# A decoder layer: fewer one-column passes, norms moved to VectorE, the last four tiles' MLP shared out, a new order

**Profile.** How to read it: one execution, slowest core, us unless ns; L and a number is a source line. 1 busy time by engine, 2 the same in 40 slices (tenths; PEclk the granted TensorE clock), 3 DMA queues, 4 the chain that set the end, 5 groups by cost and what they waited for, 6 DMA issues and landing times.

```text
span 294.0 us, 9501 instructions
## 1 busy us (share of the span) xinstructions
PE 273.0 (93%) x3805; PEld 219.9 (75%) x3825; DVE 248.5 (85%) x664; ACT 229.4 (78%) x501; POOL 130.6 (44%) x247
## 2 busy tenths in 40 slices
PE   6899868999999999999999998999999999998794
PEld 6777756887778778677778786887787778776573
DVE  1479997887999898699996797887899998999992
ACT  2477895897869986987969879699878799786543
POOL 7333445486472663342624436436425635233200
PEclk9999999999999999999999999999999999999999
DMA  6971001000000201100101010000001000000001
GB/s 217 407 327 38 20 1 38 2 20 20 20 20 9 85 2 38 36 3 20 36 24 36 20 38 3 19 21 18 2 3 38 3 19 1 20 19 5 18 20 36
DMA packets 8682, 12.66 MB, mean 43 GB/s; under 512 B 1088, under 2 KB 7232, under 8 KB 8384
## 3 DMA queue, kind: packets, MB, share of 16 engines
q1 hardware_dynamic: 7344, 10.10, 10.1%
q10 hardware_dynamic: 1296, 1.98, 1.9%
HBM read 9.97 MB, written 2.10 MB: 41 GB/s over the span
## 4 chain that ended last, share of the span: by engine, by line
PE 47%; DVE 22%; ACT 17%; DMA 6%; issue 4%; POOL 2%; ACTq 1%; POOLq 0%; SPq 0%; DVEq 0%
PE psum L672 13%; PE psum L678 11%; PE psum L684 6%; PE psum L726 6%; PE psum L700 4%; PE psum L718 4%; DMA ctx_sb<-in_ctxT 3%; DMA xin<-in_xs 2%; PE psum L710 2%; DVE negmax L1061 2%; ACT hT L591 1%; DVE hh L1198 1%; ACT hr L586 1%; DVE hh L1193 1%; DVE wgu_q L1044 1%
## 5 line engine op out<-in xcount | busy, mean ns | idle before, releaser
L726 PE MATMUL psum<-wgu_q,xqT 128*128 128x512 bf16 x108 | 27.7, 379 | 2.1 <-ACT xqT L570 1.0
L333 POOL TENSOR_TENSOR x1b<-x,vectors_sb 128x256 f32<-128x256 f32 x16 | 11.7, 729 | 30.6 <-DVE x L1088 24.1
L342 POOL TENSOR_SCALAR probB<-expB,hi_all 128x1024 f32<-128x1024 f32 x16 | 18.4, 1148 | 13.9 <-ACT expB L559 13.6
L1061 DVE TENSOR_REDUCE negmax<-psum 128x16 f32<-128x1024 f32 x16 | 19.5, 1219 | 4.3 <-PE psum L700 4.1
L591 ACT ACTIVATE hT<-psum 128x1024 bf16<-128x1024 int16 x16 | 16.4, 1025 | 7.1 <-PE psum L684 7.0
L586 ACT ACTIVATE hr<-hh,codedc,hsc 128x1024 f32<-128x1024 f32 x16 | 19.8, 1240 | 2.5 <-DVE hsc L1245 2.3
L684 PE MATMUL psum<-ident,probN 128*128 128x128 f32 x128 | 19.1, 279 | 2.8 <-POOL probN L315 1.4
L1078 DVE TENSOR_REDUCE sumA<-probA 128x16 f32<-128x1024 f32 x16 | 19.4, 1211 | 2.0 <-ACT probA L480 1.8
L718 PEld LDWEIGHTS psum<-vB,probB 128*64 128x64 f32 x512 | 16.3, 138 | 6.2 <-POOL probB L342 2.5
L726 PEld LDWEIGHTS psum<-wgu_q,xqT 128*128 128x128 bf16 x128 | 11.9, 98 | 11.2 <-ACT xqT L570 0.8
L309 POOL TENSOR_TENSOR probN<-probA,rsumA 128x512 f32<-128x512 f32 x16 | 16.7, 1045 | 7.7 <-DVE rsumA L1083 7.6
(11 more groups left out here) (154 smaller groups left out, 853.9 us busy)
## 6 DMA issues: line engine op xcount, KB each, us to landing
xin<-in_xs SPq DMA_DIRECT2D x16, 128.0 KB, 2.6
wgu_f<-in_wgu SPq DMA_DIRECT2D x1, 2048.0 KB, 14.2
out<-fin SPq DMA_DIRECT2D x16, 128.0 KB, 1.7
ctx_sb<-in_ctxT SPq DMA_DIRECT2D x13, 128.0 KB, 2.1
wdn_f<-in_wdn SPq DMA_DIRECT2D x1, 1024.0 KB, 15.7
vectors_sb<-in_vectors ACTq DMA_DIRECT2D x1, 514.5 KB, 9.4
wv<-in_wv ACTq DMA_DIRECT2D x2, 256.0 KB, 6.0
wk<-in_wk SPq DMA_DIRECT2D x2, 256.0 KB, 5.5
```

The costliest lines, as they stand in the source:

```text
L342: pool.tensor_scalar(probB(n)[:], expB(n)[:], hi_all[:, n:n + 1], E_LO, ALU.min, ALU.max)\
L726: last = pe.matmul(bank(k), x[:, c, :], wgu_q[:, c, f0:f0 + HALF], start=(c == 0), stop=(c == CC - 1))
L1061: dve.tensor_reduce(negmax(n)[:].rearrange("p (r m) -> p r m", r=PC), score_rows(SC_A[n]), AX.X, ALU.max, negate=True)\
```

**Old kernel.**

| | us |
|---|---|
| median of runs | 294.84 |
| profiled execution: its time, its span | 295.86, 294.0 |
| busy: PE, DVE, ACT, POOL | 273.0, 248.5, 229.4, 130.6 |
| DVE 128x1 passes sx, sx2, hk, hd (L1173, L1183, L1225, L1250), mean ns | 193, 142, 200, 197 |
| DVE hmax of one half (L1203, L1218), mean ns | 677, 674 |
| DVE sumA, 128x16 from 128x1024 (L1078), mean ns | 1211 |
| DVE fin (L1257), mean ns | 474 |
| chain at the end: hr L586, transposes, hT L591, down matmuls, fin L1257, in all | 4.6 |

**Computes.**

```python
x = x + self_attention(layernorm(x))            # 16 heads of 16, causal
x = x + cross_attention(layernorm(x), ctx)      # its output is scaled and layer-normed (gamma, beta)
x = x + ffn(layernorm(x))

def ffn(x):                                     # 256 -> 2 x 1024 -> 256
    a, b = split(quant(x) @ ternary(w_gate_up).T)
    return quant(silu(a) * b) @ ternary(w_down).T

def quant(x):                                   # to 8 bits by the row's largest absolute value
    scale = 127 / max(max(abs(x), axis=-1), 1e-5)
    return clip(round(x * scale), -128, 127) / scale
```

**Patch.** The scaling of norms A and B becomes one VectorE operation, and their shift goes. sx goes; sx2, hk and hd move to GpSimd; hs1 is merged into hs2. The two maxima of the inner row's halves become one. For tiles 12 to 15 ScalarE makes xr, and h0 is done by GpSimd from a copy that ScalarE makes of the PSUM bank. For tiles 12 to 14 ScalarE scales the down projection and GpSimd adds x2. All banks, the order of every engine's list and the counts of hold_clock are new. `...` stands for what is left out.

```diff
 # GpSimd
-            def do_shiftA(n):
-                pool.tensor_scalar(shiftA(n)[:], mvA(n)[:, 0:1], rstdA(n)[:], -1.0, ALU.mult, ALU.mult)
-            def do_shiftB(n):
...
+            def do_sx2(n):
+                pool.wait_ge(sems["xclip_ready"], n + 1)
+                pool.tensor_scalar(sx2(n)[:], amax(n)[:, 1:2], wscale[:, 0:1], 0.5 / QMAX, ALU.mult, ALU.mult)
+            def do_h0_late(n):                      # tiles 12 to 15
+                pool.tensor_tensor(hh(n)[:, 0:HALF], hh(n)[:, 0:HALF], up_s(n)[:], ALU.mult)
+            def do_hk(n):
+                pool.tensor_scalar(hsc(n)[:, 0:1], sx2(n)[:], sx2(n)[:], 2.0, ALU.mult, ALU.mult)
+            def do_hd(n):
+                pool.tensor_scalar(hsc(n)[:, 3:4], hmax(n)[:, 1:2], wscale[:, 1:2], 1.0 / QMAX, ALU.mult, ALU.mult)
+            def do_fin_late(n):                     # tiles 12 to 14
+                pool.tensor_tensor(fin(n)[:], fin_s(n)[:], x2(n)[:], ALU.add)
 # ScalarE
-            def do_xnA(n):
-                act.activation(xnA(n)[:], xin(n)[:], ACT.Identity, bias=shiftA(n)[:], scale=rstdA(n)[:])
-            def do_xnB(n):
...
+            def do_xr_late(n):                      # tiles 12 to 15
+                act.activation(xrC(n)[:], xcC(n)[:], ACT.Identity, bias=codedc[:], scale=sx(n)[:, 1:2])
+            def do_up0_copied(n):                   # tiles 12 to 15
+                act.activation(up_s(n)[:], bank(UP_0[n][1]), ACT.Copy)
+            def do_fin_scaled(n):                   # tiles 12 to 14
+                act.activation(fin_s(n)[:], bank(DOWN[n], C), ACT.Identity, scale=hsc(n)[:, 3:4])
 # VectorE
+            def do_xnA(n):                          # xnB likewise, from x1, mvB and rstdB
+                dve.tensor_scalar(xnA(n)[:], xin(n)[:], mvA(n)[:, 0:1], rstdA(n)[:], ALU.subtract, ALU.mult)
-            def do_sx(n): ...
-            def do_sx2(n): ...
-            def do_hmax0(n): ...
-            def do_hmax1(n): ...
-            def do_hk(n): ...
-            def do_hs1(n): ...
-            def do_hd(n): ...
+            def do_hmax(n):
+                dve.tensor_reduce(hmax(n)[:, 0:1], hh(n)[:], AX.X, ALU.max, apply_absolute_value=True)
             def do_hs2(n):
-                dve.tensor_scalar(hmax(n)[:, 3:4], hmax(n)[:, 2:3], EPS, None, ALU.max)
+                dve.tensor_scalar(hmax(n)[:, 1:2], hmax(n)[:, 0:1], hsc(n)[:, 0:1], EPS, ALU.mult, ALU.max)
```

More of the change, by code:

```diff
@@ L42, in score_set @@
     return tuple(first + step * k for k in range(PC))
[L47 to L69, removed]
-BV_Y = 5
+def turns(*tiles):
+    return {tile: k + 1 for k, tile in enumerate(tiles)}
+XT_A = (0, 1, 3, 5, 5, 5, 4, 5, 1, 2, 4, 5, 6, 2, 5, 6)
+QK_1 = (0, 1, 3, 7, 5, 4, 6, 2, 1, 2, 5, 5, 7, 6, 1, 2)
+V_1 = (2, 2, 6, 6, 3, 3, 2, 7, 6, 5, 0, 6, 0, 1, 6, 6)
+SC_A = tuple(score_set(*k) for k in ((4, 1), (1, 1), (0, 1), (0, 1), (0, 1), (0, 1), (3, 1), (3, 1), (4, 1), (1, 1), (1, 1), (1, 1), (4, 1), (2, 1), (0, 1), (4, 1)))
@@ new lines @@
+PT_0 = (4, 4, 5, 0, 7, 2, 0, 2, 7, 1, 6, 2, 2, 4, 0, 0)
+PT_1 = (0, 7, 5, 2, 5, 7, 1, 1, 0, 6, 5, 6, 7, 5, 2, 0)
+PV_A = (0, 4, 5, 6, 0, 4, 2, 2, 6, 7, 3, 1, 7, 4, 3, 4)
+Y_A = (0, 4, 1, 6, 0, 2, 2, 3, 6, 7, 3, 7, 7, 6, 6, 0)
+XT_B = (4, 7, 4, 7, 3, 7, 2, 0, 6, 0, 6, 0, 2, 3, 0, 0)
+Q_2 = (6, 6, 4, 6, 5, 3, 2, 6, 0, 5, 0, 2, 4, 3, 0, 0)
+K_2 = (3, 4, 4, 4, 7, 1, 1, 0, 5, 6, 3, 7, 0, 1, 2, 7)
+V_2 = (1, 2, 0, 2, 0, 0, 6, 7, 0, 6, 6, 4, 2, 1, 2, 5)
+SC_B = tuple(score_set(*k) for k in ((0, 1), (0, 1), (3, 1), (3, 1), (3, 1), (1, 1), (1, 1), (1, 1), (0, 1), (4, 1), (0, 1), (0, 1), (4, 1), (4, 1), (1, 1), (1, 1)))
@@ new lines @@
+PV_B = (6, 4, 0, 0, 0, 0, 7, 4, 1, 1, 6, 6, 2, 1, 1, 2)
+OT_B = (1, 4, 1, 0, 0, 0, 7, 0, 1, 1, 5, 6, 2, 1, 6, 2)
+Y_B = (0, 4, 1, 4, 0, 0, 0, 0, 1, 1, 5, 4, 0, 1, 6, 6)
+XQT = (5, 2, 3, 1, 2, 6, 0, 2, 2, 7, 3, 0, 6, 2, 0, 7)
+UP_0 = ((0, 1), (1, 3), (4, 5), (1, 0), (7, 5), (6, 0), (4, 7), (2, 5), (0, 1), (4, 3), (4, 5), (1, 4), (6, 7), (0, 5), (2, 6), (6, 5))
+UP_1 = ((7, 5), (2, 7), (6, 7), (4, 5), (2, 3), (1, 2), (3, 1), (3, 4), (7, 5), (7, 5), (3, 2), (0, 5), (0, 5), (2, 6), (0, 5), (7, 2))
@@ new lines @@
+H_T = (1, 1, 7, 6, 0, 4, 3, 7, 2, 5, 1, 7, 7, 0, 5, 6)
+DOWN = (1, 7, 7, 7, 7, 4, 3, 7, 1, 2, 6, 7, 7, 0, 5, 6)
+W_SUM = 4
+BV_T = 0
+BV_Y = 5
+TURN_XR_READY = turns(0, 1, 2, 3, 4, 5, 6, 7, 8, 9, 10, 11)
+TURN_XR_LATE = turns(12, 13, 14, 15)
+TURN_UP0_COPIED = turns(12, 13, 14, 15)
+TURN_H0_LATE = turns(12, 13, 14, 15)
+TURN_H0_DONE = turns(0, 1, 2, 3, 4, 5, 6, 7, 8, 9, 10, 11)
+TURN_FIN_SCALED = turns(12, 13, 14)
+TURN_FIN_LATE = turns(12, 13, 14)
+TURN_FIN_READY = turns(0, 1, 2, 3, 4, 5, 6, 7, 8, 9, 10, 11, 15)
@@ L363, in do_rstdC @@
                     .then_inc(sems["rstdC"], 1)
+            def do_sx2(n):
+                pool.wait_ge(sems["xclip_ready"], n + 1)
+                pool.tensor_scalar(sx2(n)[:], amax(n)[:, 1:2], wscale[:, 0:1], 0.5 / QMAX, ALU.mult, ALU.mult)\
+                    .then_inc(sems["sx2_ready"], 1)
+            def do_h0_late(n):
+                if n in TURN_UP0_COPIED:
+                    pool.wait_ge(sems["up0_copied"], TURN_UP0_COPIED[n])
+                pool.wait_ge(sems["u0_done"], n + 1)
+                pool.tensor_tensor(hh(n)[:, 0:HALF], hh(n)[:, 0:HALF], up_s(n)[:], ALU.mult)\
+                    .then_inc(sems["h0_late"], 1)
@@ new lines, in do_hk @@
+            def do_hk(n):
+                if n >= 2:
+                    pool.wait_ge(sems["hs4_done"], n - 1)
+                pool.wait_ge(sems["sx2_ready"], n + 1)
+                pool.tensor_scalar(hsc(n)[:, 0:1], sx2(n)[:], sx2(n)[:], 2.0, ALU.mult, ALU.mult)
+            def do_hd(n):
+                pool.wait_ge(sems["hs2_done"], n + 1)
+                pool.tensor_scalar(hsc(n)[:, 3:4], hmax(n)[:, 1:2], wscale[:, 1:2], 1.0 / QMAX, ALU.mult, ALU.mult)\
+                    .then_inc(sems["hd_ready"], 1)
@@ L365, in _ @@
+            def do_fin_late(n):
+                if n in TURN_FIN_SCALED:
+                    pool.wait_ge(sems["fin_scaled"], TURN_FIN_SCALED[n])
+                landed(pool, out_stored, n - 2)
+                pool.tensor_tensor(fin(n)[:], fin_s(n)[:], x2(n)[:], ALU.add)\
+                    .then_inc(sems["fin_late"], 1)
+            second_ones()
+            do_vepsA(0); do_rstdA(0)
             first_zeros()
+            do_vepsA(1); do_rstdA(1)
             causal_mask()
-            do_vepsA(0); do_rstdA(0); do_shiftA(0)
@@ L566, in do_oTB @@
                     .then_inc(sems["oTB_ready"], 1)
+            def do_xr_late(n):
+                act.wait_ge(sems["xmul_ready"], n + 1)
+                act.activation(xrC(n)[:], xcC(n)[:], ACT.Identity, bias=codedc[:], scale=sx(n)[:, 1:2])\
+                    .then_inc(sems["xr_late"], 1)
             def do_xqT(n):
@@ L836, in do_xq_t @@
             def do_xq_t(n):
-                pe.wait_ge(sems["xr_ready"], n + 1)
+                if n in TURN_XR_READY:
+                    pe.wait_ge(sems["xr_ready"], TURN_XR_READY[n])
+                if n in TURN_XR_LATE:
+                    pe.wait_ge(sems["xr_late"], TURN_XR_LATE[n])
                 transposes(bank16(XQT[n], C), codes(xrC(n)), CC, identb)\
@@ L876, in _ @@
             project(bank(BV_Y, C), bvT, w_sb["wo2"]).then_inc(s_bvw, 1)
+            pe.wait_ge(sems["kT1_ready"], 2); do_p_t_0(0); do_k1(2); do_p_t_1(0)
+            hold_clock(11, 7)
+            do_pvA(0); pe.wait_ge(sems["kbd0_ready"], 3); do_scores(1); do_yA(0); do_v1(2); do_q1(3); do_k1(3)
+            pe.wait_ge(sems["sub1_done"], 2); do_scores(2)
+            pe.wait_ge(s_bors, 1)
+            do_xn_t_A(4)
             pe.wait_ge(s_wsum, 3)
@@ new lines, in _ @@
+            do_q1(7); do_xn_t_A(8); do_k1(7); pe.wait_ge(sems["expB_done"], 3); do_stB(3)
+            pe.wait_ge(sems["xnT_A_ready"], 9); do_h_t(0); pe.wait_ge(sems["x1_ready"], 5); do_pvB(2)
+            pe.wait_ge(sems["expB_done"], 4); do_scores(6); do_down(0); pe.wait_ge(sems["onB_ready"], 3)
+            do_pvB(3); pe.wait_ge(sems["kbd0_ready"], 8); do_p_t_0(5); pe.wait_ge(sems["fin_ready"], 1)
+            do_o_t_B(2); do_p_t_1(5); pe.wait_ge(sems["pT0_ready"], 6); do_xq_t(1)
+            pe.wait_ge(sems["sub1_done"], 7); do_xn_t_B(4); do_yB(2); do_up1(1); pe.wait_ge(sems["yD_ready"], 3)
@@ new lines, in _ @@
+            pe.wait_ge(sems["pT0_ready"], 7); do_v2(4); pe.wait_ge(sems["sub1_done"], 8); do_stB(4)
+            pe.wait_ge(sems["xnT_B_ready"], 6); do_down(1); do_p_t_1(6); pe.wait_ge(sems["expB_done"], 5)
+            do_q2(5); pe.wait_ge(sems["fin_ready"], 2); do_scores(8); do_pvB(4); do_pvA(6)
+            pe.wait_ge(sems["qbd01_ready"], 6); do_xq_t(2); do_p_t_1(7); do_yA(6); do_o_t_B(4)
+            pe.wait_ge(sems["sub1_done"], 9); do_up0(2); do_yB(4); pe.wait_ge(sems["x1_ready"], 7); do_p_t_0(7)
@@ new lines, in _ @@
+            do_xq_t(3); do_up1(2); do_pvA(7); pe.wait_ge(sems["yD_ready"], 5); do_up0(3)
+            pe.wait_ge(sems["oTA_ready"], 8); do_xn_t_B(6); do_up1(3); do_yA(7); do_q2(6)
```

(79 more changed lines are left out.)

646 lines of the change are left out of this document (298 added, 348 removed).

**Predicted.** The prediction took TensorE as the limit in the middle and VectorE at the end. From 294.8 us it subtracted 1 us for the middle and 4.5 us for the end: 289.3 us, range 284.5 to 294.0 us.

**After the run.** Run time went down by 1.7%.

| | before | after |
|---|---|---|
| median of 4 runs, us | 294.71 (294.43 to 295.10) | 289.89 (289.12 to 290.36) |
| ratio, 95% interval | | 0.9833 [0.9806, 0.986] |
| profiled execution: time, span, us | 295.86, 294.0 | 289.59, 287.5 |
| busy PE, PEld, DVE, ACT, POOL, us | 273.0, 219.9, 248.5, 229.4, 130.6 | 271.9, 222.7, 240.9, 217.4, 146.0 |

The kernel is 4.8 us (1.7%) faster by the medians (6.3 us by the two profiled executions). PEld is TensorE's loading of weights.

What follows compares the result with a forecast made beforehand.

Steps and rivals of the forecast that it cites:

- TensorE is nearly full in the middle: Middle, 180 to 210 us: TensorE busy 29.83 of 30 us, its own work stays, so only 1 us of time gained.
- The term of the end: Last four tiles: 10.5 us of work leaves VectorE, the limit there; somewhat under half shortens the path, 4.5 us.
- The prices from rows: VectorE, 16 tiles: one-column passes and merged maximum free 18.2 us; 32 norm passes at 0.382 us add 12.2 us.
- the middle's 6 us of freed time: Middle: VectorE gains some 6 us, from 18.2 us taken away and 12.2 us of norms added.
- The strongest other way: Middle, new order: sx2, hk, hd behind GpSimd passes, norms in VectorE's list; TensorE loses 0.4 us a tile, 297 us; slower 0.12.

**Why the number came out right and the place wrong.**

The kernel takes 289.89 us and the prediction said 289.3, but it put 1 us of the gain into the middle and 4.5 us into the end. The runs show the reverse. That the sum came out is luck: one term was too small and the other too large by about as much.

**The main cause.** The gain is made before 240 us, and it comes from the moved work and the new order as one piece: with VectorE's one-column passes and ScalarE's 32 norm scalings off the lists, in an order laid out for that, TensorE waits less for its operands. Between 60 and 240 us its weight loads waited 12.7 us for the other engines before and 8.5 us after. At 240 us it had 6.5 us more of weight loads behind it than in the kernel before, 3.0 of them from the first 60 us (unused clock-holding matmuls not counted). Neither half does it alone, as far as it was tried. The new order with all of the old work takes 305.77 us, 10.5 us more than before. In the old order the one-column passes alone, changed, take 301.35 us, 6.3 us more, and with the norms 306.73 us, 11.7 us more. In the new order the one-column passes put back cost 7.5 us and the norms 10.0 us, each more than the whole gain of 4.8. In the table, waits are those of weight loads for ScalarE, VectorE and GpSimd, longer than 0.15 us each, and the last column is the time after 240 us beyond the weight loads still to do then (again without the clock-holding ones), all in us:

| kernel | ratio to before | PEld busy, 60 to 240 us | waits, 60 to 240 us | beyond loads, from 240 us |
|---|---|---|---|---|
| before | 1 | 139.98 | 12.7 | 26.3 |
| after | 0.9833 | 143.49 | 8.5 | 26.4 |
| after, tail (xr, h0, fin of the last tiles) back on VectorE | 0.991 | 143.21 | 8.9 | 28.6 |
| after, weight setup back in one row | 0.9929 | 143.23 | 8.9 | 26.7 |
| after, one-column passes back | 1.0087 | 140.00 | 13.6 | 30.9 |
| after, norms back on ScalarE and GpSimd | 1.0174 | 137.73 | 17.3 | 29.6 |
| new order, all old work | 1.0369 | 137.20 | 18.0 | 34.6 |
| old order, one-column passes changed | 1.0202 | 138.22 | 14.2 | 29.7 |
| old order, these and norms changed | 1.0378 | 135.16 | 19.5 | 32.2 |

Where the moved one-column passes, the moved norms or the new order are missing, TensorE's progress in the middle is no better than before, at the same granted clock of 1.00 in that stretch, and its waits are longer. They name the engine that got the work: VectorE 7.2 us with the one-column passes back (2.8 in the kernel after), ScalarE 14.6 us with the norms back (4.8 in the kernel after). The tail and the setup act outside of the middle. The five slower kernels lose at the end as well, 3 to 8 us by the last column, so their prices are not those of the middle alone. How much of the 6.5 us belongs to the work and how much to the order has no answer here, since each has the other sign alone. The order here is the lists, the PSUM banks and the clock-holding matmuls together; none of the three was tried alone, and another place for the moved work in the old lists might lose less.

**The step that failed: "TensorE is nearly full in the middle".** The prediction read that from TensorE's 29.83 busy microseconds of 30 between 180 and 210 us, and so counted 1 us for 6 us less on VectorE and 32 scalings less on ScalarE. Matmul records overlap, and the profile models their ends, so their busy time closes over short waits: from 60 to 240 us of the kernel before, matmuls waited 3.5 us by their records, and weight loads 12.7. Weight loads were busy 23.98 us of the 30, four fifths. From 60 to 240 us matmuls went from 175.09 to 176.94 us busy of 180, loads from 139.98 to 143.49. The Trainium skill, in its page "Perfetto Trace Analysis", section "Identifying the Most-Contended Engine", says that matmul busy time judges badly how close TensorE is to its limit, because matmuls are pipelined, and names the busy share of weight loads, beside the share of peak arithmetic, as what to use instead. This trace agrees on the loads: they were at 78% before and rose to 80% after, where 97% and 98% of matmul time seemed to leave no room.

**The term of the end was too large.** From 10.5 us of VectorE work taken out of the last four tiles the prediction counted somewhat under half, 4.5 us. Putting xr, h0 and fin back there costs 1.8 us (291.64 us in the execution at full clock) to 2.3 us (by the ratios). What was taken away did come off VectorE, which falls from 9.59 to 6.62 busy microseconds between 270 and 280 us; but the last tile's way from x2 to hr became 3.2 us longer: some 1.2 us from x2 to xr, 1.3 us from xr, now on ScalarE, to the first u, and 0.6 us from there to hr, with h0 on GpSimd. The end as a whole gave nothing: from 240 us on both kernels take 26.3 and 26.4 us beyond their real weight loads. With the tail back on VectorE that is 28.6 us, so the tail's 2 us pay for what the rest of the change loses there.

**The prices from rows were too high, and too low.** 18.2 us were to leave VectorE by its one-column passes and the second maximum. That is over all 16 tiles, and 4.6 us of it were counted again in the end's 10.5, so that the middle's 6 us of freed time were too many from the start. Put back, these passes' records add up to 18.0 us (less the passes that they replace), yet VectorE is busy only 12.5 us longer: records of successive passes overlap, by 57 ns a pass over the 96 of them. In the kernel before, all VectorE records add up to 289.7 us in 248.5 us of busy time. The new norm passes, taken as 0.382 us, are 0.468 and 0.462, 14.9 us and not 12.2. VectorE as a whole went down by 7.6 us, not by the 11.9 that the rows give (18.2 + 5.9 of the tail without the one-column passes - 12.2). The one maximum over 1024 values was priced right: 1.205 us for an estimate of 1.21.

**The strongest other way was real, but it was the old order's.** The prediction feared that sx2, hk and hd behind passes of about 1.05 us in GpSimd's list would hold up TensorE, and ended at 297 us by that. In the old order it happens: the chain goes from probB on GpSimd (79.59 us) to sx2 (80.79) to another tile's rstdB (81.92), to ScalarE's xnB and TensorE's transposes (83.80), and that kernel takes 301.35 us. Such stretches are a part of its loss: between 60 and 240 us it is 1.8 us of weight loads behind (138.22 against 139.98), and after 240 us it takes 3.4 us longer beyond its loads (29.7 against 26.3), 1.5 us of that at most by the place of the last tile's sx2. The prediction saw the new order as a risk to the gain; in these kernels it is what the gain needs.

**A rival that stands for a part.** The setup of the weights might have made the gain: before, the quantising steps fill VectorE from 39.61 to 46.4 us in the chain. Back in one row in the kernel after they cost 2.8 us, and that kernel is still 0.7% faster than before, so they are not the whole. Spread out in the kernel before they did not help: 2.5 us slower. Both kernels ran at a lower mean clock of TensorE (0.988 to 0.994) in every execution, and with the tail back on VectorE such a clock alone went with 0.9 to 2.1 us more than at full clock. What the place of the setup is worth at full clock stays open.

**What to carry to other kernels.**

Judge TensorE's room by the busy share of its weight loads, and compare two kernels by the loads that each has behind it at the same time; that says in which stage the time was won. Where engines run fixed lists, price moved work and its order as one change: a less busy engine can go with a slower kernel if the moved pass lands behind a long one, and one part tried alone can have the wrong sign. Take the durations of short passes in a row as upper bounds of what they occupy, and count work that is freed in two places only once.

**What the runs showed of the hardware that was not expected.**

TensorE's clock fell after a short stretch with little work. With the weight setup back in one row, TensorE was busy 0.30 of the 2 us from 36 to 38 us, after 1.73 of the 2 before; then the granted clock was 0.72, 0.50 and 0.92 in the next three stretches of 2 us, while its busy time was 2.00 in each. 0.50 is the lower of its two levels, 1.2 of 2.4 GHz. With the tail back on VectorE the same came at another place, far ahead of the edit: busy 2.43 of 4 us from 44 us, then a granted clock of 0.59:

```profile
44.00:48.00 4.00, 2.43 (x61) 1.82 (x62) 3.72 (x6) 3.44 (x9) 3.23 (x3) 0.99 0.00 0
48.00:52.00 4.00, 4.00 (x41) 3.93 (x39) 3.79 (x7) 0.15 (x1) 4.00 (x5) 0.59 0.01 4
```

That kernel took 291.64 us in the execution without such a fall, and 292.52 to 293.76 us in the four at a mean clock of 0.994. With the one-column passes back on VectorE it came there too (2.43 of 4 us, then 0.61). The Trainium skill, in its page "TensorE: Matmul & The Clock Gate", section "Part 1: The HAM clock gate (the "warmup" mystery)", says that a gate passes all or half of the clock's pulses by how busy the array has been; the rows agree, with 0.50 after 0.30 of 2 us. What sets whether a given execution falls, no run here shows.

GpSimd's multiply of two 128x512 operands took 1269 ns as h0 of the last tiles, where it writes over one of them, and 1056 and 1074 ns as the two halves of probN. A VectorE pass over 128x256 with two per-row operands took 462 to 468 ns, with one 414 ns in the same kernel and 382 ns in the kernel before.
